# First attention of a fused conv/attention chain: scores accumulated by key differences, and probability sums split between accumulating DMAs, GpSimd and VectorE

**Trace summary.** One profiled execution on the slowest core, in us unless ns is written; L12 is line 12 of the kernel. 1 busy time (PEld: TensorE's weight loads), 2 busy tenths in 40 slices (PEclk: granted clock), 3 DMA queues, 4 the chain that ended last, 5 costly groups with the idle time before them and its releaser, 6 DMA issues. The chain is left out here.

```text
span 2806.0 us, 43490 instructions; the slowest of 8 cores (2802.7 to 2806.0 us)
## 1 busy us (share of the span) xinstructions
PE 2656.8 (95%) x16619; PEld 856.0 (31%) x16619; DVE 2324.8 (83%) x3712; ACT 1516.5 (54%) x1710; POOL 1137.5 (41%) x766
## 2 busy tenths in 40 slices
PE   6999999999999999999996878999999999999997
PEld 2333333333333333333333531222222222222224
DVE  6898999999999989989987967888888888888852
ACT  4444444444444444444462335666666666666674
POOL 0577777777777777777784710000000000000000
PEclk7999999999999999999997978999999999999997
DMA  1000000000000000000000000000000000000000
GB/s 54 1 1 1 1 1 1 1 1 1 1 1 1 1 1 1 1 1 1 1 2 1 1 0 0 1 1 1 1 1 1 1 1 1 1 1 1 1 1 9
DMA packets 1537, 7.19 MB, mean 3 GB/s; under 512 B 304, under 2 KB 816, under 8 KB 1200
## 3 DMA queue, kind: packets, MB, share of 16 engines
q1 hardware_dynamic: 1040, 3.00, 0.4%
q10 hardware_dynamic: 288, 1.40, 0.2%
HBM read 3.76 MB, written 0.59 MB: 2 GB/s over the span
## 5 line engine op out<-in xcount | busy, mean ns | idle before, releaser
L1441 DVE TENSOR_REDUCE mxp<-ps 128x1 f32<-128x512 f32 x2448 | 1572.5, 685 | 287.8 <-PE ps L1000 256.6
L685 ACT ACTIVATE probs<-ps 128x1024 f32<-128x1024 f32 x1296 | 1293.6, 1023 | 949.1 <-PE ps L1046 618.8
L1010 PE MATMUL ps<-probs,arena 128*64 128x512 f32 x5184 | 1327.7, 612 | 4.5 <-ACT osb L666 4.5
L539 POOL TENSOR_TENSOR acc<-acc,probs 128x592 f32<-128x592 f32 (+1 forms) x288 | 425.3, 1477 | 310.1 <-ACT probs L685 306.5
L1000 PE MATMUL ps<-arena,QA 64*128 64x512 f16 x2448 | 499.1, 380 | 40.2 <-DVE mxp L1441 15.2
L539 POOL TENSOR_TENSOR acc_odd<-acc_odd,probs 128x592 f32<-128x592 f32 (+1 forms) x288 | 504.7, 1753 | 6.5 <-ACT probs L685 5.8
L558 POOL TENSOR_TENSOR X<-X,tmp 64x512 f32<-64x512 f32 x34 | 47.5, 1397 | 1075.1 <-ACT tmp L705 1073.8
L1426 DVE TENSOR_TENSOR acc<-acc,probs 128x432 f32<-128x432 f32 (+1 forms) x612 | 476.9, 779 | 5.5 <-ACT probs L685 1.9
L1010 PEld LDWEIGHTS ps<-probs,arena 128*64 128x64 f32 x5184 | 286.2, 135 | 578.6 <-issue 549.6
L1046 PE MATMUL ps<-QA,arena 64*128 64x512 f16 x2592 | 407.5, 377 | 0.0
L1046 PE MATMUL ps<-QB,arena 64*128 64x512 f16 x1296 | 262.5, 377 | 0.0
(11 more groups left out here) (179 smaller groups left out, 1143.1 us busy)
## 6 DMA issues: line engine op xcount, KB each, us to landing
X<-image SPq DMA_DIRECT2D x3, 768.0 KB, 13.0
par<-params ACTq DMA_DIRECT2D x1, 1136.5 KB, 13.2
out_dram<-arena SPq DMA_DIRECT2D x4, 144.0 KB, 2.0
par<-params ACTq DMA_DIRECT2D x1, 235.0 KB, 7.3
arena<-X SPq DMA_DIRECT2D x2, 24.0 KB, 2.4
```

Source lines behind the costliest of these rows:

```text
L539: pool.tensor_tensor(sums, probs[:, (n - 2) % SLOTS, cols_here] if p < 4 else sums, probs[:, n % SLOTS, cols_here], ALU.add).then_inc(acc_ ...
L685: act.activation(probs[:, n % SLOTS, :], S[n % 2], ACT.Exp).then_inc(probs_ready, 1)
L1010: mm = pe.matmul(OB[side(t), :], VX[:, 2 * p + t, :], probs[:, (cg * PAIRS + p) % SLOTS, t * QC:(t + 1) * QC], start=p == 0, stop=p == PAI ...
L1441: dve.tensor_reduce(mxp[:, cg % 2, qt, at(HV * kc + e, 1)], bank_of("max", cg, v, e), AX.X, ALU.max).then_inc(max_taken[b], 1)
```

**Old kernel.**

| | before |
|---|---|
| time, median of 3 runs | 2809.66 us (2807.76 to 3140.22) |
| profiled execution: its own time | 2807.82 us |
| profiled execution: span of the slowest core | 2806.0 us |
| spans of the eight cores | 2802.7 to 2806.0 us |
| mean granted TensorE clock | 0.97 on every core |
| busy: TensorE matmul | 2656.8 us, 95% |
| busy: VectorE | 2324.8 us, 83% |
| busy: ScalarE | 1516.5 us, 54% |
| busy: GpSimd | 1137.5 us, 41% |
| DMA | 7.19 MB in 1537 packets |

**Computes.**

```python
theta_x = conv1x1(x, theta_w, theta_b).reshape(b, c, n).transpose(0, 2, 1)
phi_x = conv1x1(x, phi_w, phi_b).reshape(b, c, n)
g_x = conv1x1(x, g_w, g_b).reshape(b, c, n).transpose(0, 2, 1)
f = jnp.einsum('bnc,bcm->bnm', theta_x, phi_x)
attn = jax.nn.softmax(f, axis=-1)
y = jnp.einsum('bnm,bmc->bnc', attn, g_x)
y = y.transpose(0, 2, 1).reshape(b, c, h, w)
w_y = conv1x1(y, w_w, w_b)
w_y = (w_y - bn_mean) * (bn_gamma * rsqrt(bn_var + EPS)) + bn_beta     # per channel
return w_y + x
```

**Modification.** In the first attention, the first two pairs of a chunk get their scores as before. Every later pair does not start its banks anew: it adds the products of the key differences (keys of this pair minus keys of two pairs earlier, as high and low parts `DH` and `DL`) to the scores that the bank still holds, in three products, without the one of the maxima. The differences are computed once by GpSimd from full-precision keys `K32`, which ScalarE writes during the projection. The probability sums are split anew: columns 0 to 511 (the even key tile of a pair) are added up by DMAs issued by GpSimd, plain copies for a chunk's first two pairs and accumulating ones after, in two alternating chains that are merged by one more accumulating DMA per chunk; GpSimd adds columns 512 to 831 and VectorE 832 to 1023, both into one tile. ScalarE waits for the DMA of a slot, too, before it writes it. Some steps at the chunks' borders move by two pairs.

```diff
--- before.py
+++ after.py
@@ -47,14 +47,16 @@
 SHIFT_ROW = 0
 SHIFT_SCALE = 128.0
 
-GCOLS = 592
-GCOL_LAST = 430
+DCOLS = QC
+GCOLS = 320
 
 AHEAD = 8
 
-
-FOLD_AT, DENOMINATOR_AT, KEEP_AT, RECIPROCAL_AT, OUT_AT, FINISH_AT = 4, (7, 4), (11, 7), (7, 4), (13, 9), 17
-SPREAD_AT, BIAS_AT, MAXIMA_AT = (9, 6), (16, 12), 30
+FRESH = 2
+
+
+MERGE_AT, FOLD_AT, DENOMINATOR_AT, KEEP_AT, RECIPROCAL_AT, OUT_AT, FINISH_AT = 2, 6, (9, 4), (13, 7), (9, 4), (15, 9), 19
+SPREAD_AT, BIAS_AT, MAXIMA_AT = (11, 6), (18, 12), 30
 QUERIES_AT, ROUND_AT, ROW_AT, SHIFT_AT = 18, 19, (31, 30), (33, 31)
 
 RING = (4, 5, 7)
@@ -136,13 +138,6 @@
         places[key] = b, newest[b], maxima[b]
         newest[b] = key
     return places
-
-
-def gpsimd_columns(cg):
-
-    return GCOL_LAST if cg % LCH == LCH - 1 else GCOLS
-
-
 
 
 TAPS = 9
@@ -304,7 +299,8 @@
         V = arena[:, 0:HN]
         VX = V.rearrange("p (t k) -> p t k", k=VT)
         keys = arena[:, HN:3 * HN].bitcast(F16)
-        KH, KL = (keys[:, i * HN:(i + 1) * HN] for i in range(2))
+        KH, KL, DH, DL = (keys[:, i * HN:(i + 1) * HN] for i in range(4))
+        K32 = arena[:, 3 * HN:4 * HN]
 
         QA = sb("QA", [P, QBUF, QC], F16)
         QB = sb("QB", [P, QBUF, QC], F16)
@@ -315,7 +311,7 @@
         rcol = sb("rcol", [P, QT])
         probs = sb("probs", [P, SLOTS, 2 * QC])
         acc = sb("acc", [P, 2, 2 * QC])
-        acc_odd = sb("acc_odd", [P, GCOLS])
+        acc_odd = sb("acc_odd", [P, 2, DCOLS])
         dsum = sb("dsum", [P, QC])
         osb = sb("osb", [P, QC])
         rden = sb("rden", [P, QC])
@@ -326,6 +322,7 @@
             return par[:, PLACE[name]:PLACE[name] + WIDTH[name]]
 
         conv_weights = par[:, PLACE["cv0"]:PLACE["cv0"] + KW * P]
+        diff32 = [dsum[:, :], osb[:, :]]
         probs_all = probs[:, :, :].rearrange("p a b -> p (a b)")
         ident, group8, centre, tapmask, tapbatch, lane_of, swt, cw1t, cb1b, cb2n, vb0, vb2 = (
             block_of(n) for n in ("ident", "group8", "centre", "tapmask", "tapbatch", "lane_of", "swt", "cw1t", "cb1b", "cb2n",
@@ -416,6 +413,7 @@
         bn_sd = sem("bn_sd")
         k_ps, q_ps, v_ps = sem("k_ps"), sem("q_ps"), sem("v_ps")
         k_hi, q_hi = sem("k_hi"), sem("q_hi")
+        k_32, diff_32, diff_hi, diff_ready = sem("k_32"), sem("diff_32"), sem("diff_hi"), sem("diff_ready")
         q_ready = sem("q_ready")
         proj_taken = sem("proj_taken")
         max_ready = [sem(f"max_ready{b}") for b in range(len(RING))]
@@ -431,7 +429,8 @@
         scores_ready = sem("scores_ready")
         probs_ready = sem("probs_ready")
         pv_done = sem("pv_done")
-        acc_v, acc_g, acc_joined = sem("acc_v"), sem("acc_g"), sem("acc_joined")
+        acc_v, acc_g = sem("acc_v"), sem("acc_g")
+        acc_dma, merged = [sem("acc_dma0"), sem("acc_dma1")], sem("merged")
         dsum_ready = sem("dsum_ready")
         ones_ready = sem("ones_ready")
         o_taken = sem("o_taken")
@@ -515,36 +514,53 @@
                 pool.wait_ge(zeroed, 2 + i)
             pool.memset(swb[:, :], 0.0).then_inc(zeroed, 1)
             pool.memset(cfw[:, :], 0.0).then_inc(zeroed, 1)
+            pool.sem_inc(acc_g, SLOTS)
+
+            def key_differences(ch):
+
+
+                lo, hi, buf = max(ch * QC, FRESH * KT), (ch + 1) * QC, diff32[ch % 2][:, 0:min(QC, (ch + 1) * QC - FRESH * KT)]
+                pool.wait_ge(k_32, ch + 1)
+                wait(pool, diff_ready, ch - 1)
+                pool.tensor_tensor(buf, K32[:, lo:hi], K32[:, lo - FRESH * KT:hi - FRESH * KT], ALU.subtract).then_inc(diff_32, 1)
+                pool.wait_ge(diff_32, ch + 1)
+                pool.tensor_copy(DH[:, lo:hi], buf).then_inc(diff_hi, 1)
+                pool.wait_ge(diff_hi, ch + 1)
+                pool.tensor_tensor(DL[:, lo:hi], buf, DH[:, lo:hi], ALU.subtract).then_inc(diff_ready, 1)
+
+            for ch in range(NCH):
+                key_differences(ch)
             pool.memset(xpad[:, 0, :], 0.0).then_inc(l1_zero, 1)
             pool.memset(xpad[:, HH + 1, :], 0.0).then_inc(l1_zero, 1)
             pool.memset(xpad[:, 1:HH + 1, 0:1], 0.0).then_inc(l1_zero, 1)
             pool.memset(xpad[:, 1:HH + 1, W + 1:W + 2], 0.0).then_inc(l1_zero, 1)
-            pool.sem_inc(acc_g, SLOTS)
 
             def add_sums(cg, p):
 
 
-
+                n, k, cols_here = cg * PAIRS + p, p % 2, slice(DCOLS, DCOLS + GCOLS)
+                pool.wait_ge(probs_ready, n + 3)
+                wait(pool, acc_dma[k], 16 * (n // 2))
+                if p == 0:
+                    wait(pool, dsum_ready, cg)
+                sums = (acc, acc_odd)[k][:, cg % 2, 0:DCOLS]
                 if p < 2:
+                    pool.dma_start(sums, probs[:, n % SLOTS, 0:DCOLS]).then_inc(acc_dma[k], 16)
+                else:
+                    pool.dma_start(sums, probs[:, n % SLOTS, 0:DCOLS], accum_op=ALU.add).then_inc(acc_dma[k], 16)
+                if p == 0:
                     return
-                n, cols_here = cg * PAIRS + p, slice(0, gpsimd_columns(cg))
-                sums = acc_odd[:, cols_here] if p % 2 else acc[:, cg % 2, cols_here]
-                pool.wait_ge(probs_ready, n + 3)
-                if p == 2:
-                    wait(pool, dsum_ready, cg)
-                elif p == 3:
-                    wait(pool, acc_joined, cg)
-                else:
-                    pool.wait_ge(acc_g, SLOTS + n - 1)
-                pool.tensor_tensor(sums, probs[:, (n - 2) % SLOTS, cols_here] if p < 4 else sums, probs[:, n % SLOTS, cols_here],
-                                   ALU.add).then_inc(acc_g, 3 if p == 3 else 1)
-
-            def join_sums(cg):
-
-                cols_here = slice(0, gpsimd_columns(cg))
-                pool.wait_ge(acc_g, SLOTS + (cg + 1) * PAIRS)
-                pool.tensor_tensor(acc[:, cg % 2, cols_here], acc[:, cg % 2, cols_here], acc_odd[:, cols_here],
-                                   ALU.add).then_inc(acc_joined, 1)
+                if p > 1:
+                    pool.wait_ge(acc_g, SLOTS + n)
+                so_far = probs[:, (n - 1) % SLOTS, cols_here] if p == 1 else acc[:, cg % 2, cols_here]
+                pool.tensor_tensor(acc[:, cg % 2, cols_here], so_far, probs[:, n % SLOTS, cols_here],
+                                   ALU.add).then_inc(acc_g, 2 if p == 1 else 1)
+
+            def merge_sums(cg):
+
+                for k in range(2):
+                    pool.wait_ge(acc_dma[k], 16 * (cg + 1) * PAIRS // 2)
+                pool.dma_start(acc[:, cg % 2, 0:DCOLS], acc_odd[:, cg % 2, :], accum_op=ALU.add).then_inc(merged, 16)
 
             def finish(att, c, b, cg, added_up=0):
 
@@ -552,7 +568,6 @@
                 rows = side(b)
                 if att == 0:
                     pool.wait_ge(acc_g, SLOTS + added_up)
-                    pool.wait_ge(acc_joined, added_up // PAIRS)
                 pool.wait_ge(added, cg + 1)
                 xc = X[rows, at(c * QC, QC)]
                 pool.tensor_tensor(xc, xc, tmp[rows, :], ALU.add).then_inc(chunk_out, 1)
@@ -562,9 +577,11 @@
                 for cg in range(LCH):
                     for p in range(PAIRS):
                         add_sums(cg, p)
+                        if p == MERGE_AT and cg > 0:
+                            merge_sums(cg - 1)
                         if p == FINISH_AT and cg > 0:
                             finish(0, (cg - 1) // HV, (cg - 1) % HV, cg - 1, cg * PAIRS + p + 1)
-                    join_sums(cg)
+                merge_sums(LCH - 1)
 
             def attend1():
                 for cg in range(LCH, 2 * LCH - 1):
@@ -644,10 +661,10 @@
                     act.wait_ge(k_ps, idx + 1)
                     kh, bank = KH[:, at(ch * QC, QC)], ps[:, 3 * j, :]
                     if att == 0:
-                        ins = act.activation(kh, bank, ACT.Identity, bias=col("k0"))
+                        act.activation(kh, bank, ACT.Identity, bias=col("k0")).then_inc(k_hi, 1)
+                        act.activation(K32[:, at(ch * QC, QC)], bank, ACT.Identity, bias=col("k0")).then_inc(k_32, 1)
                     else:
-                        ins = act.activation(kh, bank, ACT.Identity, bias=col("k2_lo"), scale=col("k_lo"))
-                    ins.then_inc(k_hi, 1)
+                        act.activation(kh, bank, ACT.Identity, bias=col("k2_lo"), scale=col("k_lo")).then_inc(k_hi, 1)
 
                 for ch in range(NCH):
                     chunk(ch, ch % 2)
@@ -682,6 +699,8 @@
                 if n < LCH * PAIRS + SLOTS:
                     act.wait_ge(acc_v, n + 1)
                     act.wait_ge(acc_g, n + 1)
+                    if n >= SLOTS:
+                        act.wait_ge(acc_dma[n % 2], 16 * ((n - SLOTS) // 2 + 1))
                 act.activation(probs[:, n % SLOTS, :], S[n % 2], ACT.Exp).then_inc(probs_ready, 1)
 
             def pad_rows(lo, hi, outputs):
@@ -1039,12 +1058,17 @@
 
                     pe.wait_ge(probs_ready, cg * PAIRS + p + 1)
                     tile = at(p * KT, KT)
```

(23 more changed lines are left out.)

**Outcome.** The edit cost 1.4% of the run time.

| | before | changed |
|---|---|---|
| first measurement, median | 2837.49 us | 2850.75 us (2843.7 to 2927.49) |
| its ratio | | 1.0141, interval 1.0095 to 1.0188 |
| measured again, beside the experiments, median | 2808.17 us | 2805.69 us (2794.09 to 2971.95) |
| its ratio | | 1.000, interval 0.9968 to 1.0032 |
| profiled execution, first measurement: own time, span | 2807.82, 2806.0 us | 2843.7, 2841.9 us |

The medians are over all runs; the ratios leave out runs in which a whole die was slowed, which both kernels have. The forecast was 2700 us. The kernel became 1.4% slower in one measurement and equal in the other; neither is a change of 2%, and the saving that was forecast did not come.

The account below looks back on a forecast made before the run. TensorE was taken to bound the first attention at about 2.18 us a pair. The sum was 2810 - 129 (dropped products) + 4 (last merge) + 15 (friction) = about 2700 us, range 2668 to 2860.

Parts of the forecast that it names:

- The saving: First attention, TensorE: 612 score products of 0.21 us dropped, about 129 us less, a pair at about 1.98 us.
- the new differences: Projection and first pass: 27 GpSimd operations of about 1.3 us fall where GpSimd is idle; nothing counted.
- VectorE's term: First attention: VectorE's add falls from 741 ns to about 0.4 us, its load from 1.98 to about 1.6 us a pair.
- GpSimd's own add: First attention: 320 columns instead of 592, about 0.9 us instead of 1.48, leaving 1.05 us a pair to issue a DMA.
- The DMA chains: First attention: a 256 KB accumulating DMA takes 3 to 4.2 us, barely fitting the 3.96 us between a chain's issues.
- 15 us of friction: Whole kernel: an allowance of perhaps 15 us for some friction of waits.
- The tail: End of the first attention: the last merge adds one DMA latency, 3 to 5 us.
- The clock: First attention: TensorE taken as bound at full granted clock; no term for a change of clock.
- The rival of the prediction: First attention: accumulating DMA takes 5 us, its chain sets 2.5 us a pair, end near 3010 us; slower had 0.23.

**Why the prediction was wrong.**

**Main cause.** The dropped product was worth 109 us. The new sums took about 77 us of it back, and a granted clock that stepped down to 0.81 on some cores about 32 us more, so that nothing was left. With the key differences alone, sums as before, the kernel took 2699.1 us against 2808.25. With the new sums added, the cores whose clock stayed whole ended at 2763 to 2780 us, where they had ended at 2691 to 2697: about 77 us later. Some 62 of these come because the accumulating DMAs and the adders hold each of 648 pairs at 2.10 us instead of 2.00, and about 14 come behind the last exponential, because the DMAs are late there. And with differences and new sums together the granted clock steps down to 0.81 on all cores in one profile and on two in the other, and two cores or more lost clock in every run: cores that spent 319 us at 0.81 ended at 2801 us, and in the first measurement, with 672 to 801 us there, at 2820 to 2842 us. (The first attention's last exponential ended at 1474.6 us in the kernel before and at about 1360 with the differences alone; what lies between there and 1600 us is mostly the next layer.)

**The saving: right in kind, 20 us too large.** It was said that 612 products of 0.21 us, 129 us, leave the engine that sets the pace, and that a pair then takes 1.98 us. With the differences alone it was 109 us and 2.00 us. That the new differences cost next to nothing in the projection was right: the first exponential began at 70.8 to 73.1 us, where before it began at 69.3 to 71.2.

**VectorE's term: wrong.** Its add of 192 columns was put at 0.4 us, by columns, and its load at 1.6 us a pair. On a core at full clock the add took 0.83 us, and VectorE was busy 670 of 700 us, 2.0 us a pair. An add that meets no GpSimd add takes 0.34 to 0.35 us. But of 252 VectorE adds that began while a GpSimd add was running, 241 ended 0.2 to 0.3 us after it, as if they stood still until GpSimd was done and then did their 192 columns; another 35 began up to 0.5 us before a GpSimd add, and nearly all of those ended 0.22 us after it too, so that they took 1.1 to 1.9 us. The cost of such an add is the rest of the other engine's add, not its own columns. The 741 ns that were scaled by columns held such waits already: in the kernel before, the adds that met none took 0.59 to 0.60 us, and 169 of 312 began during a GpSimd add and ended 0.46 to 0.47 us after it. What comes behind the GpSimd add thus goes with VectorE's columns (0.22 us for 192, 0.46 us for 432), which is why it reads as standing still first. GpSimd's own add was put at 0.9 us and took 1.17 us in the median, and it issues a DMA first, which begins about 0.6 us earlier. By the Trainium skill, "SBUF — State Buffer", section "SBUF: two separate sides", VectorE with two SBUF inputs and GpSimd share a port pair under an exclusive lock, and the later one blocks for the whole instruction. By that, the trace agrees: the end times follow GpSimd's, not the columns. With the DMAs cut to 32 columns, and GpSimd and VectorE as they are, the kernel took 2733 us, 34 us more than with the differences alone, most of it for issuing and adding.

**The DMA chains: wrong by a little, and it mattered.** An estimate of 3 to 4.2 us was said to "barely" fit in 3.96 us. A 256 KB accumulating DMA landed in 3.3 us, within the estimate, but the next one of its chain starts only about 0.53 us after the landing, and not every DMA is that fast: with the engines' adds left out, issues of one chain stood 4.16 us apart on average, 2.07 us a pair, and the kernel took 2752 us with VectorE a third idle. I had allowed 15 us of friction for all waits together. DMA chains alone (2.07), GpSimd's issues and adders alone (2.035) and both (2.10) were all above the 2.00 us of the differences. With both, on a core at full clock, every one of 332 DMAs in 700 us was still held up by the one before it, so there the chains had no room left.

**The tail: wrong by 10 us or more.** For the end of the first attention only the merging DMA was counted, 3 to 5 us, and it did take 3.3 us to land there. But when the last exponential had ended, six accumulating DMAs were still to be issued, and the sums were ready 18.2 us after it, where it had been 3.7 us in the kernel before. The same delay, 18 us, stands in the kernel with the new sums and four products.

**The clock: not in the prediction.** It assumed that 1.00 of before would hold. The same TensorE work at 0.81 gives 12 to 14% fewer pairs in a stretch; 319 us of that are about 40 us, and the cores hit ended 32 us after the median of the others. The 672 to 801 us of the first measurement went with 50 to 72 us more than the 2770 us that the cores at full clock took in the mean in the second, which is less than this rate would give; why is not shown. Every kernel that lacked one ingredient kept off this level in its trace: with the differences and the old sums, with DMAs of a sixteenth of the bytes, without the engines' adds, and with the product of maxima or one of zeros left in TensorE's sequence; only the one with the old sums had two cores with a little less clock, in one run of four. The kernels with narrow DMAs and without the adds ran once each. So, as far as these runs show, it takes three dense products, DMA traffic and adders together; that it is a limit of current or power was not measured. The Trainium skill, "TensorE: Matmul & The Clock Gate", section "Seeing it yourself", describes a peak-current limiter that grants 13/16 of the clock, 1.95 GHz, to a whole die once three of its cores run dense matmuls, and says that zeroed inputs escape it. By that, the level agrees (0.81), and the product of zeros is in line with it, though only one of four score products was zero. The trace differs on two points: before ran eight dense cores at 1.00, and the steps came by pairs of cores, with cores 0 and 1 at 0.81 for 319 us while 2 and 3 of the same die had none.

**The rival of the prediction** was a DMA chain that sets the pace with 5 us a round and 3010 us in the end. The mechanism is there, but at about 4.15 us a round of two pairs, so 2.07 us a pair and not 2.5.

What stays open: why fewer cores stepped down in the second measurement, whether three products of plain keys beside the new sums would lower the clock as well, and how the 62 us of slower pace at full clock divide between the chains and the adders where both act. Their separate costs, 53 us for the kernel without the adds and 34 us for the one with narrow DMAs, overlap.

**What to carry to other kernels.**

Before giving GpSimd a new task ahead of its adds, look at when VectorE's adds will meet them: an overlapped add costs until the other engine is done, so a smaller share of columns may free nothing. A chain of dependent DMAs costs landing plus wait plus issue each round; compare that with the time that the chain has, and leave room, and add what of the chain is still to come when the last input is ready. Where all engines and the DMA queues are near full on eight cores, the granted clock is one of the terms: run the half of a change that takes work away by itself, as it may be the better kernel (here 3.7% faster).

**What the runs showed of the hardware.**

- A third level of the granted clock, 0.81, on all cores at times the first time, in stretches of about 3 to 38 us, and on cores 0 and 1 alone the second, in two stretches of about 160 us. In sum it was alike to within 1.6 us on the two cores of a pair (0 and 1, 2 and 3, and so on).
- The accumulating DMAs from SBUF to SBUF move about 123 / 0.69 = 178 GB/s of counted bytes when busy (with the new sums alone), against 126 / 0.43 = 293 GB/s of the loads at the start of the kernel before. Cut from 256 to 16 KB it still took 2.1 to 2.4 us to land instead of 3.3.
- A GpSimd add of 320 columns in place took 1.17 us in the median by its record, which begins before the DMA issue ahead of it has ended, where 592 columns had taken 1.48: fewer columns helped it less than in proportion as well.
